# Every second expert's gate/up product as three fp32r products of high and low parts

## The chip, the cores and the metric

The kernel runs on one core of one Trainium2 chip. The metric is the device time of one execution in microseconds (us). Three timed runs gave 374.32, 376.07 and 376.82, median 376.07.

## The reference, cut to what matters

The block is a gated cross-attention followed by a mixture of experts, on x of shape (16, 128, 256), that is 2048 tokens of 256 elements, in float32:

```
x = x + tanh(g_xattn) * long_convolution_attention(ctx, ctx, layernorm(x))
x = x + tanh(g_ffn) * ffn(layernorm(x))
# in ffn: 32 experts, top 4 of them per token, at most 128 tokens per expert, F = 176
g = einsum('ech,ehf->ecf', buf, w_gate)
u = einsum('ech,ehf->ecf', buf, w_up)
y = einsum('ecf,efh->ech', silu(g) * u, w_down)
out = sum over a token's experts of its weight * y  +  a shared dense expert (FS = 704)
```

For one expert gate and up together are a product of 128 tokens x 256 by 256 x 352, down is 128 x 176 by 176 x 256.

## The kernel before, in words

The first half (to about 180 us) is the convolution and the routing; it writes each token's row four times into a table in memory, sorted by expert. The shared dense expert is cut into 40 units, put between other work by a table of places; its gate and up units already work with high and low parts, `swgu` and `xnT`, in type fp32r (`split_product`, L941 to L947). The last nine units (31 to 39, `UNITS_EXPERT`, L45) are placed in the first nine experts.

Then come the 32 experts, in one software pipeline written out by hand. TensorE's order in iteration e (L1122 to L1131) is: transpose the rows of expert e+3 (`x_tr`, L1085), gate and up of e+2 in one product (`gate_up_e`, L1094), transpose the activations of e+1 (`a_tr`, L1104), down of e (`down_e`, L1113), and for e below 9 a unit of the shared expert. ScalarE does in iteration e `e_silu(e)` (L591), `e_xT(e+2)` (L584, two instructions that bring the transposed rows from PSUM to SBUF with the scale `wn`), and silu of the shared unit. VectorE does `e_act(e+2)` (L865, silu times up), `e_aT(e+1)` (L871), `e_yout(e)` (L877, L878: the result times the token's weight), and the use of the shared unit. GpSimd sends each expert's result to memory with an add (L440), into three accumulators, of which the experts from 24 on use two, and the last two experts use accumulator 0; an add waits for the add before it into the same accumulator. At the end SyncE loads the accumulators (`load_sum`, L315), VectorE adds them to x (L896) and SyncE writes the output (L324).

Each engine executes its list in order, so an instruction that waits holds all that stand behind it. The waits are on semaphores: for instance `e_gu` counts finished gate/up products, `e_y` finished down products. The experts' weights come through a ring of 16 slots (`NW`), 5 of which (`NPRE`) are filled while the convolution still uses the rest of the memory; a slot is filled again by SyncE after the down product of the expert given by `PACE` (L302).

Of the kernel before, what the change touches and what calls it, by code (L numbers as in the profile page):

```python
# [6 lines left out]
F32R = mybir.dt.float32r  # L7
BF16 = mybir.dt.bfloat16
U32 = mybir.dt.uint32
ALU = mybir.AluOpType  # L10
# [3 lines left out]
P = 128  # L14
# [16 lines left out]
KPAD = 384  # L31
KVR = 8
HPARTS = 4
NPRE, NW, NX, NO = 5, 16, 8, 8
CLOSE, TAIL = 24, 2

FAR = 1.0e6
# [10 lines left out]
def flamingo_block(nc, x, ctx_in, g_xattn, g_ffn, ssm_kernel, ssm_D, w_norm, w_router, w_gate, w_up,  # L48
# [5 lines left out]
    with ExitStack() as stack:  # L54
        def sb(name, shape, dt=F32):
            return stack.enter_context(nc.sbuf_tensor(name, shape, dt))
# [62 lines left out]
        wr = sb("wr", [P, 2, NR])  # L119
        rows = sb("rows", [P, 2, GB, ROW])  # L120

        wsg = sb("wsg", [P, 2])
        wn = sb("wn", [P, 2])
        ident = sb("ident", [P, P])
# [71 lines left out]
        def y_out(e):  # L196
# [5 lines left out]
            oT_done x1_half x1_ready powed nb_ready coef_ready xn_ready base_ready xn_tr xnT_f xnT_high xnT_low  # L202
            lg_done topk_ready ix_done exp_done m_ready rank_done rank_used dst_ready rows_ready
            gate_done up_done silu_done act_ready down_done down_used dve pool
            e_tr e_xT e_gu e_silu e_act e_atr e_aT e_y e_yout fin_add""".split()
        s = {n: sem(n) for n in names}
        x_sem = [sem(f"x_in{g}") for g in range(G)]
        ctx_sem = [sem(f"ctx_in{i}") for i in range(GB)]
# [29 lines left out]
        def _(sp):  # L238
# [37 lines left out]
            def weights(e):  # L276
                w = e % NW
                for j, src in enumerate((w_gate, w_up)):
                    sp.dma_start(wgu[w][:, j], src[e].rearrange("(p c) f -> p c f", c=2)).then_inc(gu_sem[w], 16)
                sp.dma_start(wd[w], w_down[e].rearrange("(p c) f -> p c f", c=2)).then_inc(wd_sem[w], 16)  # L280
# [18 lines left out]
                sp.wait_ge(disp_sem[t], 16 * GB * K)  # L299
            for e in range(NX):  # L300
                load_xe(e)
            PACE = [e + 3 * e // 4 for e in range(E - NW)]  # L302
            for e in range(E):
                for j in range(E - NW):
                    if PACE[j] == e:
                        sp.wait_ge(s["e_y"], e + 1)
                        weights(j + NW)
                if e + NX < E:
                    sp.wait_ge(s["e_yout"], e + 1)
                    load_xe(e + NX)  # L310
# [134 lines left out]
        def _(act_e):  # L445
# [133 lines left out]
            def e_xT(e):  # L579
                act_e.wait_ge(s["e_tr"], e + 1)  # L580
                if e >= 2:
                    act_e.wait_ge(s["e_gu"], e - 1)
                for c in range(2):
                    ins = act_e.activation(xeT[:, e % 2, c, :], xt_out(e)[:, c * P:(c + 1) * P], ACT.Copy, scale=wn[:, c:c + 1])  # L584
                ins.then_inc(s["e_xT"], 1)

            def e_silu(e):
                act_e.wait_ge(s["e_gu"], e + 1)
# [1 line left out]
                    act_e.wait_ge(s["e_act"], e - 1)  # L590
                act_e.activation(sge[:, e % 2, :], gu_out(e)[:, 0:F], ACT.Silu).then_inc(s["e_silu"], 1)  # L591

            e_xT(0)
            e_xT(1)
            for e in range(E):
                e_silu(e)
                if e + 2 < E:
                    e_xT(e + 2)
                if 1 <= e <= len(UNITS_EXPERT):
                    silu(UNITS_EXPERT[e - 1])  # L600

        @block.vector
        def _(dve):
# [269 lines left out]
            def e_yout(e):  # L873
                if e >= NO:
# [3 lines left out]
                dve.tensor_scalar(ye[:, e % NO, :], y_out(e), xe[:, e % NX, L + e:L + e + 1], None, ALU.mult  # L878
                                  ).then_inc(s["e_yout"], 1)

            e_act(0)
            e_act(1)
            e_aT(0)
            for e in range(E):
                if e + 2 < E:
                    e_act(e + 2)
                if e + 1 < E:
                    e_aT(e + 1)
                e_yout(e)
                if e < len(UNITS_EXPERT):  # L890
                    use(UNITS_EXPERT[e])
# [14 lines left out]
        def _(pe):  # L906
# [179 lines left out]
                ins.then_inc(s["e_tr"], 1)  # L1086

            def gate_up_e(e):
                pe.wait_ge(gu_sem[e % NW], 32 * (e // NW) + 32)
                pe.wait_ge(s["e_xT"], e + 1)  # L1090
                if e >= 2:
                    pe.wait_ge(s["e_act"], e - 1)
                for c in range(2):
                    ins = pe.matmul(gu_out(e), xeT[:, e % 2, c, :], wgu[e % NW][:, :, c, :], start=(c == 0), stop=(c == 1))  # L1094
                ins.then_inc(s["e_gu"], 1)

            def a_tr(e):
# [58 lines left out]
```

## Time and profile before

| what | value |
|---|---|
| median of three runs | 376.07 us |
| profiled execution, its own time | 374.07 us |
| its span | 372.3 us |
| TensorE (PE) busy | 295.9 us, 79% |
| VectorE (DVE) busy | 220.7 us, 59% |
| ScalarE (ACT) busy | 105.0 us, 28% |
| GpSimd (POOL) busy | 200.3 us, 54% |
| mean granted TensorE clock | 0.92 of full |

PE is TensorE's matmuls and PEld its weight loads. A start time is in us from the start of the span. The profile records matmuls as pipelined: each one's length contains the way through the array, so what a matmul costs in a stream is the distance between two starts, not its length. An fp32 matmul of the program stands as two matmuls in the trace.

### The profile page before, as it was taken

Reading aid. Unit: us, or ns where it says so; the run is one execution under the profiler, and the core shown is the slowest. Engines: PE = TensorE matmul, PEld = TensorE weight load, DVE = VectorE, ACT = ScalarE, POOL = GpSimd, SP = SyncE. Lnnn points to the kernel's source line nnn. Section 1 sums busy time; section 2 is a strip of 40 time slices with the busy share of each in tenths; the row PEclk is TensorE's granted clock in tenths of the full one; section 3 lists DMA queues with packets and bytes.
Section 4 is the critical chain, followed back from the end, with each engine's and each line's share of the span. In section 5 each row is a group of like instructions: output and inputs, shape, how many; then the busy total and the mean of one; then the engine's idle time right before and its main releaser. Section 6 shows DMA issues by size and latency. Waiting matters only on the chain.

```text
span 372.3 us, 4817 instructions
## 1 busy us (share of the span) xinstructions
PE 295.9 (79%) x1472; PEld 244.2 (66%) x1472; DVE 220.7 (59%) x564; ACT 105.0 (28%) x260; POOL 200.3 (54%) x228
## 2 busy tenths in 40 slices
PE   2879286599999989984986989999999999995000
PEld 1778286588898778964674866687677777773000
DVE  3469869996979977899236221133333445447462
ACT  2234025512465003540254100333212333340000
POOL 2882965928589686846834770032421655663300
PEclk9989699989999999996969899999999999999555
DMA  5999999912011120102993004055546799999868
GB/s 173 284 316 322 287 386 379 259 35 82 32 65 48 42 86 32 64 30 64 275 248 95 1 2 127 8 154 104 123 86 148 163 244 232 245 200 252 239 190 288
DMA packets 53384, 59.63 MB, mean 160 GB/s; under 512 B 6730, under 2 KB 48966, under 8 KB 53360
## 3 DMA queue, kind: packets, MB, share of 16 engines
q1 hardware_dynamic: 44576, 49.34, 43.7%
q0 software_dynamic: 7680, 8.95, 12.7%
q10 hardware_dynamic: 1104, 1.05, 0.9%
q8 instruction: 12, 0.20, 0.2%
q14 instruction: 12, 0.10, 0.1%
HBM read 36.83 MB, written 27.21 MB: 172 GB/s over the span
## 4 chain that ended last, share of the span: by engine, by line
PE 32%; DMA 19%; DVE 19%; issue 14%; POOL 10%; SPq 2%; ACT 2%; POOLq 0%; DVEq 0%; ACTq 0%
DMA expert_sum<-arena,ide 14%; PE pg L946 6%; PE pu L946 5%; POOL expert_sum L440 5%; PE Y L934 3%; PE Y L935 3%; PE Y L936 3%; DVE arena L676 3%; PE pu L975 3%; POOL dispatched L370 3%; DMA wn<-in_L_ffn_w_norm_dram 2%; DVE arena L668 2%; PE pm L1011 2%; POOL swgu_low L402 2%; PE pg L975 2%
## 5 line engine op out<-in xcount | busy, mean ns | idle before, releaser
L440 POOL DMA_INDIRECT expert_sum<-arena,ide x32 | 49.6, 1550 | 77.6 <-DVE arena L878 68.2
L370 POOL DMA_INDIRECT dispatched<-rows,dsu x64 | 63.7, 995 | 33.3 <-issue 19.1
L360 POOL TENSOR_TENSOR arena<-arena 128x256 f32<-128x256 f32 x96 | 56.5, 624 | 2.0 <-ACT arena L454 1.6
L934 PE MATMUL Y<-arena 128*128 128x192 f32 x128 | 35.5, 361 | 19.9 <-DVE arena L668 10.1
L865 DVE TENSOR_TENSOR arena<-arena,Y 128x176 f32<-128x176 f32 x32 | 10.8, 338 | 50.2 <-ACT arena L591 50.2
L934 PEld LDWEIGHTS Y<-arena 128*128 128x128 f32 x128 | 23.6, 207 | 23.9 <-issue 13.4
L676 DVE TENSOR_REDUCE arena<-arena 128x128 f32<-128x1024 f32 x32 | 38.8, 1211 | 0.1
L935 PE MATMUL Y<-arena 128*128 128x192 f32 x128 | 34.1, 351 | 0.0
L936 PE MATMUL Y<-arena 128*128 128x192 f32 x128 | 33.4, 345 | 0.0
L482 ACT ACTIVATE silu<-pg 128x512 f32<-128x512 f32 x20 | 11.9, 595 | 71.3 <-PE pg L946 71.3
L584 ACT ACTIVATE arena<-Y,wn 128x128 f32<-128x128 f32 x64 | 20.0, 364 | 40.5 <-PE Y L1085 40.4
L1094 PE MATMUL Y<-arena 128*128 128x352 f32 x88 | 29.8, 461 | 0.0
L975 PE MATMUL pg<-swd,act 128*128 128x256 f32 (+1 forms) x96 | 25.7, 412 | 1.5 <-DVE act L688 1.5
L686 DVE TENSOR_TENSOR act<-silu,pu 128x512 f32<-128x512 f32 x20 | 13.7, 683 | 22.0 <-PE pu L946 17.7
L975 PE MATMUL pu<-swd,act 128*128 128x256 f32 (+1 forms) x96 | 25.8, 413 | 0.0
L935 PEld LDWEIGHTS Y<-arena 128*128 128x128 f32 x128 | 25.0, 208 | 0.0
L936 PEld LDWEIGHTS Y<-arena 128*128 128x128 f32 x128 | 24.9, 208 | 0.0
L975 PEld LDWEIGHTS pg<-swd,act 128*128 128x128 f32 (+1 forms) x96 | 18.2, 202 | 7.6 <-issue 5.4
L946 PE MATMUL pg<-xnT_high,swgu_high 128*128 128x512 f32 x48 | 21.5, 448 | 1.6 <-DVE x_sb L694 1.6
L975 PEld LDWEIGHTS pu<-swd,act 128*128 128x128 f32 (+1 forms) x96 | 18.5, 203 | 5.9 <-issue 3.6
L896 DVE TENSOR_TENSOR x_sb<-x_sb,shared 128x512 f32<-128x512 f32 x24 | 15.9, 689 | 10.3 <-DMA shared<-expert_sum 10.2
L668 DVE TENSOR_TENSOR arena<-Y,arena 128x512 f32<-128x512 f32 x32 | 21.8, 680 | 0.0
(148 smaller groups left out, 597.5 us busy)
## 6 DMA issues: line engine op xcount, KB each, us to landing
expert_sum<-zrow SPq DMA_DIRECT2D x3, 2176.0 KB, 16.9
shared<-expert_sum SPq DMA_DIRECT2D x24, 256.0 KB, 5.6
dispatched<-zrow SPq DMA_DIRECT2D x1, 4624.0 KB, 22.3
arena<-dispatched SPq DMA_DIRECT2D x32, 144.5 KB, 3.4
arena<-in_L_ffn_w_gate_dram SPq DMA_DIRECT2D x22, 176.0 KB, 3.4
arena<-in_L_ffn_w_up_dram SPq DMA_DIRECT2D x22, 176.0 KB, 4.7
arena<-in_L_ffn_w_down_dram SPq DMA_DIRECT2D x22, 176.0 KB
arena<-taps SPq DMA_DIRECT2D x4, 512.0 KB, 5.9
```

Of the source, the lines that this page charges most:

```text
L360: ins = pool.tensor_tensor(o[:, :, blk], i0, i1, ALU.mult)
L370: pool.indirect_dma_start(buf, bass.IndirectOffsetOnAxis(ap=dsu[:, t % 2, j:j + 1], axis=0), rows[:, t % 2, j // K, :], None, bounds_check ...
L440: pool.indirect_dma_start(accs[a], bass.IndirectOffsetOnAxis(ap=ide[:, e % NO:e % NO + 1], axis=0), ye[:, e % NO, :], None, compute_op=ALU ...
L584: ins = act_e.activation(xeT[:, e % 2, c, :], xt_out(e)[:, c * P:(c + 1) * P], ACT.Copy, scale=wn[:, c:c + 1])
L668: dve.tensor_tensor(z[:, :, :, 4:8], y[:, :, 1:3].rearrange("l e a r t -> l e (a r) t"), qs[1].broadcast_to([P, 16, 8, 4]), ALU.mult).then ...
L676: dve.tensor_reduce(oT[:, g % 2, :, 2 * HD * p:2 * HD * (p + 1)].rearrange("l e (a j) -> l a e j", a=2), Z[:, p % 2].rearrange("l (a e) j ...
L934: pe.matmul(yv[:, 0], TT[:, h, P:L], kvv[:, 0], start=True, stop=True)
L935: pe.matmul(yv[:, 1], TT[:, h, 0:P], kvv[:, 0], start=True, stop=False)
L936: ins = pe.matmul(yv[:, 1], TT[:, h, P:L], kvv[:, 1], start=False, stop=True)
L946: ins = pe.matmul(out_, swgu[a][:, c, col:col + P], xnT[b][:, gs % 2, c, :], start=(k == 0), stop=(k == n - 1))
L975: ins = pe.matmul(down_out(b), act[0:w, j, b * S:(b + 1) * S], swd[0:w, j, :], start=(j == 0), stop=(j == NJ - 1))
L1094: ins = pe.matmul(gu_out(e), xeT[:, e % 2, c, :], wgu[e % NW][:, :, c, :], start=(c == 0), stop=(c == 1))
```

## The change

For odd experts gate/up is no longer one fp32 product of `xeT` by the weights. ScalarE copies the transposed rows and the weights into fp32r tiles (`xs[HI]`, `we[HI]`), VectorE subtracts these from the originals into `xs[LO]`, `we[LO]`, and TensorE sums high x high, high x low and low x high, for each of the two halves of the 256 rows: six fp32r matmuls in place of four fp32 ones as the trace counts them. Even experts are as before. `xs` and `we` exist once each. To make room the ring has 14 slots, 3 of them filled early, and `PACE` has another rule. The pieces of the diff are, in order: the sizes and tiles, SyncE, ScalarE's `e_xT` and its new functions and loop, VectorE's new functions and loop, and TensorE's `gate_up_e`.

```diff
-NPRE, NW, NX, NO = 5, 16, 8, 8
+NPRE, NW, NX, NO = 3, 14, 8, 8
...
+        we = [sb("we_" + n, [P, 2, 2 * F], F32R) for n in ("low", "high")]
+        xs = [sb("xe_" + n, [P, 2, CAP], F32R) for n in ("low", "high")]
...
-            PACE = [e + 3 * e // 4 for e in range(E - NW)]
+            PACE = [e + e // 2 for e in range(E - NW)]
             for e in range(E):
                 for j in range(E - NW):
                     if PACE[j] == e:
                         sp.wait_ge(s["e_y"], e + 1)
+                        sp.wait_ge(s["e_w_low"], (e + 1) // 2)
                         weights(j + NW)
...
+                    if e % 2:
+                        act_e.wait_ge(s["e_x_low"], e // 2)
...
+            def e_x_high(e):
+                act_e.wait_ge(s["e_xT"], e + 1)
+                if e >= 2:
+                    act_e.wait_ge(s["e_gu"], e - 1)
+                act_e.activation(xs[HI][:], xeT[:, e % 2], ACT.Copy).then_inc(s["e_x_high"], 1)
+
+            def e_w_high(e):
+                act_e.wait_ge(gu_sem[e % NW], 32 * (e // NW) + 32)
+                if e >= 2:
+                    act_e.wait_ge(s["e_gu"], e - 1)
+                act_e.activation(we[HI].rearrange("p c (w f) -> p c w f", w=2), wgu[e % NW].rearrange("p w c f -> p c w f"), ACT.Copy
+                                 ).then_inc(s["e_w_high"], 1)
...
+            e_w_high(1)
             e_xT(0)
             e_xT(1)
+            e_x_high(1)
             for e in range(E):
                 e_silu(e)
                 if e + 2 < E:
                     e_xT(e + 2)
+                    if e % 2:
+                        e_x_high(e + 2)
+                        e_w_high(e + 2)
                 if 1 <= e <= len(UNITS_EXPERT):
                     silu(UNITS_EXPERT[e - 1])
...
+            def e_w_low(e):
+                dve.wait_ge(s["e_w_high"], e // 2 + 1)
+                dve.tensor_tensor(we[LO].rearrange("p c (w f) -> p c w f", w=2), wgu[e % NW].rearrange("p w c f -> p c w f"),
+                                  f32(we[HI][:]).rearrange("p c (w f) -> p c w f", w=2), ALU.subtract).then_inc(s["e_w_low"], 1)
+
+            def e_x_low(e):
+                dve.wait_ge(s["e_x_high"], e // 2 + 1)
+                dve.tensor_tensor(xs[LO][:], xeT[:, e % 2], f32(xs[HI][:]), ALU.subtract).then_inc(s["e_x_low"], 1)
+
+            e_w_low(1)
+            e_x_low(1)
             e_act(0)
             e_act(1)
             e_aT(0)
             for e in range(E):
                 if e + 2 < E:
                     e_act(e + 2)
+                if e % 2 == 0 and e + 3 < E:
+                    e_x_low(e + 3)
+                    e_w_low(e + 3)
                 if e + 1 < E:
                     e_aT(e + 1)
                 e_yout(e)
...
+                if e % 2:
+                    pe.wait_ge(s["e_w_low"], e // 2 + 1)
+                    pe.wait_ge(s["e_x_low"], e // 2 + 1)
+                    n = len(PARTS) * 2
+                    for k in range(n):
+                        a, b = PARTS[k // 2]
+                        ins = pe.matmul(gu_out(e), xs[a][:, k % 2, :], we[b][:, k % 2, :], start=(k == 0), stop=(k == n - 1))
```

The order of the instructions on ScalarE around one even and one odd expert late in the loop; L591 is silu and L584 the copy of the transposed rows. Before:

```order
L591 ACTIVATE arena<-Y 128x176 [waits e_act,e_gu]
L584 ACTIVATE arena<-Y,wn 128x128 [waits e_gu,e_tr]
L584 ACTIVATE arena<-Y,wn 128x128
L591 ACTIVATE arena<-Y 128x176 [waits e_act,e_gu]
L584 ACTIVATE arena<-Y,wn 128x128 [waits e_gu,e_tr]
```

Changed, where these are L609 and L589, and L596 and L602 are the new copies of the rows and of the weights:

```order
L609 ACTIVATE arena<-Y 128x176 [waits e_act,e_gu]
L589 ACTIVATE arena<-Y,wn 128x128 [waits e_x_low,e_gu,e_tr]
L589 ACTIVATE arena<-Y,wn 128x128
L596 ACTIVATE xe_high<-arena 128x256 [waits e_gu,e_xT]
L602 ACTIVATE we_high<-arena 128x704 [waits e_gu,gate_up_weights_in9]
L609 ACTIVATE arena<-Y 128x176 [waits e_act,e_gu]
```

The two copies for odd expert e stand behind the rows of e and ahead of the silu of e-1.

The same place on VectorE. Before (L865 silu times up, L871 the copy of the transposed activations, L877 and L878 the result):

```order
L865 TENSOR_TENSOR arena<-arena,Y 128x176 [waits e_atr,e_silu]
L871 COPY arena<-pm 88x256 [waits e_y,e_atr]
L877 CAST ide<-arena 128x1 [waits e_y,added0]
L878 TENSOR_SCALAR arena<-Y,arena 128x256
L865 TENSOR_TENSOR arena<-arena,Y 128x176 [waits e_atr,e_silu]
```

Changed, where these are L888, L894, L900 and L901:

```order
L888 TENSOR_TENSOR arena<-arena,Y 128x176 [waits e_atr,e_silu]
L911 TENSOR_TENSOR xe_low<-arena,xe_high 128x256 [waits e_x_high]
L906 TENSOR_TENSOR we_low<-arena,we_high 128x704 [waits e_w_high]
L894 COPY arena<-pm 88x256 [waits e_y,e_atr]
L900 CAST ide<-arena 128x1 [waits e_y,added0]
```

The two subtractions for odd expert e stand behind silu times up of e-1 and ahead of the copy of the activations of e-2.

TensorE in the changed loop, around the gate/up of an odd expert (L1134) and of an even one (L1139); L1122 transposes rows, L1149 activations, L1158 is down:

```order
L1122 MATMUL Y<-ident,arena 128x128 x2
L1134 MATMUL Y<-we_high,xe_high 128x352 x2
L1134 MATMUL Y<-we_low,xe_high 128x352 x2
L1134 MATMUL Y<-we_high,xe_low 128x352 x2
L1149 MATMUL pm<-ident,arena 88x128 x2
L1158 MATMUL Y<-arena 128x256 x2
L1122 MATMUL Y<-ident,arena 128x128 x2
L1139 MATMUL Y<-arena 128x352 x2
L1149 MATMUL pm<-ident,arena 88x128 x2
L1158 MATMUL pd<-arena 128x256 x2
```

The order of the stages is the one of before; only the products of the odd expert are others.

## Rows read from the trace of the kernel before

**Rows 1.** Windows of 288 to 333 us; the columns stand in the row above.

```profile
core 0: us, PE busy (x) PEld busy (x) DVE busy (x) ACT busy (x) POOL busy (x), PEclk, DMA share, GB/s
288.00:333.00 45.00, 45.00 (x218) 35.02 (x217) 21.91 (x73) 16.98 (x54) 27.04 (x18) 1.00 0.93 213
```

**Rows 2.** Timeline of one expert's period: start us, us, engine, line, operation.

```profile
297.95 0.39 PE L1085 MATMUL Y<-ident,arena 128*128 128x128 f32 x2
298.18 1.35 PE L1094 MATMUL Y<-first_slots,arena 128*128 128x352 f32 x4
298.38 0.63 ACT L584 ACTIVATE arena<-Y,wn 128x128 f32<-128x128 f32 x2 [0.99 <-PE Y L1085]
...
299.36 0.38 PE L1104 MATMUL pm<-ident,arena 128*88 128x128 f32 x2
...
299.56 0.32 ACT L591 ACTIVATE arena<-Y 128x176 f32<-128x176 f32 x1 [0.56 <-PE Y L1094]
299.58 1.03 PE L1113 MATMUL pd<-arena 88*128 88x256 f32 x4
299.91 0.34 DVE L865 TENSOR_TENSOR arena<-arena,Y 128x176 f32<-128x176 f32 x1 [1.15 <-ACT arena L591]
300.17 0.41 DVE L871 COPY arena<-pm 88x256 f32<-88x256 f32 x1
...
300.45 0.39 PE L1085 MATMUL Y<-ident,arena 128*128 128x128 f32 x2
```

**Rows 3.** Groups of ScalarE by line and form: busy us, mean ns, idle before.

```profile
L584 ACT ACTIVATE arena<-Y,wn 128x128 f32<-128x128 f32 x64 | 20.0, 364 | 40.5 <-PE Y L1085 40.4
L507 ACT ACTIVATE xnT_high<-xnT 128x512 fp32r<-128x512 f32 x8 | 4.6, 620 | 0.0
L539 ACT ACTIVATE swgu_high<-shared 128x1408 fp32r<-128x1408 f32 x2 | 2.6, 1378 | 0.0
```

**Rows 4.** Groups of VectorE by line and form.

```profile
L668 DVE TENSOR_TENSOR arena<-Y,arena 128x512 f32<-128x512 f32 x32 | 21.8, 680 | 0.0
L665 DVE TENSOR_TENSOR arena<-Y,arena 128x256 f32<-128x256 f32 x32 | 13.3, 416 | 11.9 <-PE Y L936 11.6
```

**Rows 5.** Timeline: fp32r products of the shared expert.

```profile
212.25 0.39 PE L946 MATMUL pg<-xnT_high,swgu_high 128*128 128x512 f32 x1
...
216.10 0.39 PE L946 MATMUL pg<-xnT_high,swgu_low 128*128 128x512 f32 x1
...
229.99 0.48 DVE L694 SCALAR_TENSOR_TENSOR x_sb<-pu,sgf,x_sb 128x256 f32<-128x256 f32 x1 [2.50 <-PE pu L975]
...
230.73 0.47 PE L946 MATMUL pg<-xnT_high,swgu_high 128*128 128x512 f32 x1 [0.78 <-DVE x_sb L694]
...
231.04 0.39 PE L946 MATMUL pg<-xnT_low,swgu_high 128*128 128x512 f32 x1
```

**Rows 6.** Timeline: experts 3 and 7, beside units of the shared expert.

```profile
242.80 0.34 DVE L865 TENSOR_TENSOR arena<-arena,Y 128x176 f32<-128x176 f32 x1 [3.93 <-ACT arena L591]
...
243.37 1.35 PE L1094 MATMUL Y<-first_slots,arena 128*128 128x352 f32 x4
...
262.98 0.59 ACT L484 ACTIVATE silu<-pg 64x512 f32<-64x512 f32 x1 [3.04 <-PE pg L946]
...
264.76 0.43 PE L1104 MATMUL pm<-ident,arena 128*88 128x128 f32 x2 [0.40 <-DVE arena L871]
```

**Rows 7.** Chain that ended last, pieces in order of time: start us, us, what.

```profile
326.50 4.47 DMA expert_sum<-arena,ide
...
332.21 6.02 DMA expert_sum<-arena,ide
...
338.97 4.83 DMA expert_sum<-arena,ide
```

**Rows 8.** Timeline of VectorE: the result of expert 28.

```profile
335.74 0.47 DVE L878 TENSOR_SCALAR arena<-pd,arena 128x256 f32<-128x256 f32 x1
```

**Rows 9.** Timeline of TensorE: a wait, and the matmuls behind it.

```profile
203.72 0.50 PE L946 MATMUL pu<-xnT_high,swgu_high 128*128 128x512 f32 x1 [2.55 <-DVE act L686]
...
204.87 0.63 PE L946 MATMUL pu<-xnT_low,swgu_high 128*128 128x512 f32 x1
```

More of the change, by code:

```diff
@@ L204, in flamingo_block @@
             gate_done up_done silu_done act_ready down_done down_used dve pool
-            e_tr e_xT e_gu e_silu e_act e_atr e_aT e_y e_yout fin_add""".split()
+            e_tr e_xT e_x_high e_x_low e_w_high e_w_low e_gu e_silu e_act e_atr e_aT e_y e_yout fin_add""".split()
         s = {n: sem(n) for n in names}
@@ L1088, in gate_up_e @@
             def gate_up_e(e):
-                pe.wait_ge(gu_sem[e % NW], 32 * (e // NW) + 32)
-                pe.wait_ge(s["e_xT"], e + 1)
                 if e >= 2:
                     pe.wait_ge(s["e_act"], e - 1)
-                for c in range(2):
-                    ins = pe.matmul(gu_out(e), xeT[:, e % 2, c, :], wgu[e % NW][:, :, c, :], start=(c == 0), stop=(c == 1))
+                if e % 2:
[5 more added lines that the diff above has]
+                        ins = pe.matmul(gu_out(e), xs[a][:, k % 2, :], we[b][:, k % 2, :], start=(k == 0), stop=(k == n - 1))
+                else:
+                    pe.wait_ge(gu_sem[e % NW], 32 * (e // NW) + 32)
+                    pe.wait_ge(s["e_xT"], e + 1)
+                    for c in range(2):
+                        ins = pe.matmul(gu_out(e), xeT[:, e % 2, c, :], wgu[e % NW][:, :, c, :], start=(c == 0), stop=(c == 1))
                 ins.then_inc(s["e_gu"], 1)
```

## The prediction

> **What bounds the kernel now.** I read the windows first. From 288 to 333 us, the experts that have no shared unit beside them, TensorE is busy for 45.00 of 45.00 us at the full clock, VectorE for 21.91 and ScalarE for 16.98 [rows 1]. The two have room on average. The timeline then shows one expert's period, 300.45 - 297.95 = 2.50 us, and that nothing on TensorE waits in it: row transposes 0.23, gate/up 1.18 (298.18 to 299.36), activation transposes 0.22, down 0.87 [rows 2]. So TensorE sets the pace of the experts. The chain of waits shows another bound at the very end: the adds into accumulator 0 (experts 24, 26, 28, 30, 31) follow one another, and the add of expert 28 starts at 338.97 [rows 7] though its result was ready at 335.74 + 0.47 = 336.21 [rows 8]. Some 2.6 us of TensorE's time is hidden there.
>
> **The change on TensorE.** Within a stream, fp32r matmuls of 512 columns start (216.10 - 212.25) / 17 = 0.2265 us apart, 18 starts being in that stretch [rows 5]. 160 columns fewer at 2.4 GHz are 0.067 less: 0.16 for 352 columns. Six cost 0.96 in place of 1.18, which is 0.22 less for each of 16 odd experts, 3.5 us in all. Bounds: 0.147, the columns alone at 2.4 GHz, and 0.227, the row of 512 unshortened. I take 0.16 since the small addition of the 512-column row is the nearest thing. By the Trainium skill, "TensorE: Matmul & The Clock Gate", section "Back-to-back issue gap", a matmul takes N/2.4 + 2.5 ns, 215.7 for 512; the trace does not agree, it shows 226.5. By that rule 352 columns would be 149 ns and my sum about 0.8 us smaller; I use the row.
>
> **The change on ScalarE and VectorE.** ScalarE's copies into fp32r take 620 ns for 512 and 1378 for 1408 elements [rows 3], 0.846 ns for each element: 0.78 us for the 704 of the weights, 0.40 for the 256 of the rows. VectorE's two-operand instructions take 416 ns for 256 and 680 for 512 [rows 4]: 0.88 us for 704, 0.42 for 256. Bounds for the 704: from below the 512-element rows as they are, 0.62 and 0.68, since more elements can't take less; from above a quarter more, 0.98 and 1.10, because the new ones read and write with strides and both operands come from SBUF, for which I have no row of this form. Neighbours overlap: two copies of 364 take 0.63 together, so 0.10 on ScalarE [rows 2, 3]; on VectorE L871 starts 0.26 after L865, which lasts 0.34, so 0.08 [rows 2]. Per two experts this adds about 1.0 us to ScalarE and 1.1 to VectorE, where 5.00 are to be had. On average it fits. It does not fit in order.
>
> **The walk through one pair.** The two copies for odd expert e+2 stand ahead of the silu of e+1, and the two subtractions behind silu times up of e+1 [the order in the part on the change]. Time 0 is the start of gate/up of odd e, which has waited:
> - TensorE: gate/up 1.07 (the first matmul behind a wait costs 0.31 at 512 columns [rows 5]; I take 0.27, then five of 0.16), activation transposes to 1.29, down to 2.16, row transposes of e+2 from 2.16.
> - ScalarE: rows of e+2 from 2.59 (0.43 behind the transposes' start, 297.95 to 298.38), done at 3.22; high rows from 3.25; high weights 0.30 later from 3.55; silu of e+1 0.68 later, 4.23. Its own input is there at 2.39 + 1.38 = 3.77 (gate/up start to silu, 298.18 to 299.56), so it is 0.46 late [rows 2].
> - VectorE: silu times up 0.35 later, 4.58; low rows 0.26 later, 4.84; low weights 0.34 later, 5.18, done at 6.06.
> - TensorE restarts gate/up of e+2 at 6.21. The 0.15 lie between the 0.03 from ScalarE to VectorE (299.56 + 0.32 to 299.91) [rows 2] and 0.26 behind three waits (229.99 + 0.48 to 230.73) [rows 5]; one of the two waits is over by then.
>
> TensorE's own work in the pair is 1.07 + 1.18 + 2 x (0.22 + 0.87 + 0.23) = 4.89. It stands 1.3 us before every odd gate/up. The pair takes 6.21 instead of 5.00: **+1.21 us**. With both `we` and `xs` single, nothing can be prepared further ahead.
>
> **How many pairs.** Experts 13, 15, ... 31 are ten such waits: +12.1. Experts 9 and 11 have a down unit of the shared expert in front, about 3 us, which covers it: -0.22 each for TensorE, and I count -0.2 for the two, as part is lost in switching types. At expert 3 the silu times up starts at 242.80; low rows 243.06, low weights 243.40 to 244.28, restart 244.43, where gate/up now starts at 243.37 [rows 6]: +1.06, less 0.11 for the shorter product, +0.95; expert 5 alike. At expert 7 silu of the half unit starts at 262.98 [rows 6]; silu of 6 0.49 later at 263.47, silu times up 263.82, low weights 264.42 to 265.30, restart 265.45, product to 266.52, where the next transposes now start at 264.76: +1.76. Expert 1: its weights are split ahead, the rows' two splits lie mostly behind gate/up of expert 0; estimate +0.4. Together 0.4 + 1.9 + 1.8 - 0.2 = 3.9, and with 12.1 TensorE ends **16.0 us** later.
>
> **What the end hides.** Result 28 is ready at 336.21 + 16.0, its add can go 0.2 later, at 352.4. The add before it into accumulator 0: result 26 comes 14.8 later than now, its add goes then and not earlier than its own result; now it goes at 332.21, about 0.6 behind that result, so at 346.4; it lands 6.02 or 4.47 later [rows 7], and the next goes 0.74 behind it (338.97 - 332.21 - 6.02): 353.2 or 351.6. I take 352.8, +13.8 against 338.97. From there on the adds, loads and outputs are as now.
>
> **Smaller edits.** 14 slots: the last weights are sent after expert 25 instead of 26, wanted earlier by one stage by ScalarE, while the pace is slower by a quarter. Nothing, or 1 us once. Three early slots in place of five: two experts' weights move behind the convolution, 50 us and more before their use; nothing. SyncE's wait for `e_w_low` is over when the down product of that expert is. The added wait of `e_xT` for `e_x_low` is for a subtraction finished a whole expert before. If ScalarE waited for late weights, silu of the expert before would wait too: that is the way in which the ring could hurt.
>
> **The sum.** 374.07 + 13.8 = 387.9 for the profiled execution. The median of the runs is 376.07, 2.0 above it, and by it the sum is 389.9. I predict **389**.
>
> **Range.** Lower bounds together: fp32r spacing 0.147 (-1), 704-element work at the 512 rows (-4.6), restart 0.03 (-1.3): 382. Upper ones: spacing 0.227 (+5), a quarter more (+4.5), restart 0.26 (+1.2): 399. The 80% range is 382 to 399.
>
> **Rivals.**
> 1. *The preparation is hidden, and TensorE's saving shows.* By the Trainium skill, "FP8 and Floating Point Precision", section "TensorE Precision Notes", true fp32 is four passes through the array, so three products should save a quarter. Rows 2 and 5 bear out the saving of 0.22 an expert. For it to show, the last subtraction must end before TensorE gets to the odd gate/up, at 4.89 instead of 6.21 in the walk: both 704-element instructions would have to take 1.3 us less of their 1.66 together. From that point on the kernel is faster: 3.5 us earlier, of which the adds of the end keep some; from 371 to 373 on the profile's scale, about 374. Against it stand the rows of both engines. Chance 4%; another 4% that most is hidden by an overlap I don't see and the time stays within 1%.
> 2. *The clock falls in the stalls.* TensorE stood for 2.55 us before 203.72, and at 204.87 a matmul takes 0.63 in place of 0.39, the lower level [rows 9]; here stalls are 1.3 us, but every 6 us. If it fell at each, the part of TensorE on the path, 1.07 + 0.22 + 0.87 = 2.16, doubles: +2.2 for each of ten pairs, 410; at every second one, 399. For it: the stalls recur. Against it: half the length, and long busy stretches between. 9%.
> 3. *fp32r with these operands runs like fp32* and the change does not do what it says: 0.295 a matmul (1.18 / 4), +0.8 an odd expert, +13 in all, 402. Against it rows 5. 2%.
>
> The forecast has 81%. Chance of faster by over 1% 0.03, within 1% 0.05, slower by over 1% 0.92; 1% is about what a measurement of this kernel can tell from no change.
>
> **What would show it.** Right: TensorE idle for 1.2 to 1.5 us before L1134 in nine or ten odd experts, released by L906; pairs of 6.2 us; L602 near 0.78 and L906 near 0.88; silu L609 of even experts directly behind L602; no waits at experts 9 and 11; PEclk full from 240 us to the last matmul. Wrong: gate/up of odd experts released by DMA (the ring), starts of L1134 0.2 apart or more, a PEclk below full in the loop, or a loop of about 110 us as now, which would mean that the walk's order does not bind.

## The result, and the profile after

| | before | changed |
|---|---|---|
| median of 10 runs (lowest to highest) | 372.96 us (369.18 to 376.82) | 385.53 us (382.54 to 386.63) |
| ratio, 95% interval | 1 | 1.0349 (1.0309 to 1.0390) |
| profiled execution, own time / span | 374.07 / 372.3 us | 384.65 / 382.9 us |
| mean granted TensorE clock | 0.92 | 0.925 |
| two experts of the late loop | 4.99 us | 6.12 us |

The changed kernel is 3.5% slower by the ratio, 3.4% or 12.6 us by the two medians. The spans differ by 10.6 only, because the profiled execution of the changed kernel reached the first gate/up of the experts at 233.28 us and that of before at 235.06. That is no gain of the change. The profiles of the experiments below, whose first half is the same work, reach it anywhere from 232.54 to 235.11. From that point to the end the two differ by 12.4 us (137.26 and 149.63), and I count from there where it matters.

The late experts first, as in [rows 1]: the same windows of the changed kernel.

```profile
core 0: us, PE busy (x) PEld busy (x) DVE busy (x) ACT busy (x) POOL busy (x), PEclk, DMA share, GB/s
288.00:333.00 45.00, 37.26 (x196) 31.32 (x195) 25.38 (x74) 20.90 (x60) 21.83 (x15) 1.00 0.89 206
```

TensorE is busy for 37.26 of 45 us where it was busy for all 45, at a full clock as before. VectorE and ScalarE are still far from full, with 25.38 and 20.90. So no engine is the bound here: something makes them wait for each other in turn. The waits of the changed kernel say which (engine, line, what it waited for, total us, times, longest):

```profile
PE Y L1134 <- DVE we_low L906: 15.3, 13, 2.3
```

Before, TensorE had no such wait in the late loop [rows 1]. Now it waits 13 times for the subtraction of the weights, 15.3 us in all: ten times about 1.11 us from expert 13 on, and before experts 3, 5 and 7. One pair in the timeline of the changed kernel (start us, us, engine, line, operation, in brackets the idle time and what ended it):

```profile
296.02 0.62 ACT L589 ACTIVATE arena<-Y,wn 128x128 f32<-128x128 f32 x2 [0.99 <-PE Y L1122]
296.68 0.42 ACT L596 ACTIVATE xe_high<-arena 128x256 fp32r<-128x256 f32 x1
297.00 0.77 ACT L602 ACTIVATE we_high<-first_slots 128x704 fp32r<-128x704 f32 x1
...
297.68 0.30 ACT L609 ACTIVATE arena<-Y 128x176 f32<-128x176 f32 x1
298.01 0.34 DVE L888 TENSOR_TENSOR arena<-arena,Y 128x176 f32<-128x176 f32 x1 [1.60 <-ACT arena L609]
298.09 0.39 PE L1122 MATMUL Y<-ident,arena 128*128 128x128 f32 x2
298.26 0.42 DVE L911 TENSOR_TENSOR xe_low<-arena,xe_high 128x256 fp32r<-128x256 f32 x1
...
298.60 0.89 DVE L906 TENSOR_TENSOR we_low<-first_slots,we_high 128x704 fp32r<-128x704 f32 x1
299.40 0.41 DVE L894 COPY arena<-pm 88x256 f32<-88x256 f32 x1
299.58 0.56 PE L1134 MATMUL Y<-we_high,xe_high 128*128 128x352 f32 x2 [1.11 <-DVE we_low L906]
...
299.99 0.48 PE L1134 MATMUL Y<-we_low,xe_high 128*128 128x352 f32 x2
300.30 0.49 PE L1134 MATMUL Y<-we_high,xe_low 128*128 128x352 f32 x2
300.63 0.38 PE L1149 MATMUL pm<-ident,arena 128*88 128x128 f32 x2
```

Read the rows of ScalarE and VectorE down: each follows the one above. ScalarE brings the rows (L589), copies them high (L596), copies the weights high (L602), and only then does the silu (L609) whose input had been there since about 297.2: 295.82, where that gate/up starts, and the 1.38 of [rows 2]. VectorE cannot use it before 298.01, and has idled 1.60 us for it, although the high parts that its next two instructions need were ready or nearly so. Then the low rows and the low weights, done at 298.60 + 0.89 = 299.49. TensorE, which had finished its transposes, starts gate/up at 299.58. It is one serial walk through two engines that were both half idle.

The new instructions, from the groups by line and form (busy us, mean ns, idle before), to be read beside [rows 3, 4]:

```profile
L906 DVE TENSOR_TENSOR we_low<-arena,we_high 128x704 fp32r<-128x704 f32 x13 | 11.5, 885 | 0.0
L602 ACT ACTIVATE we_high<-arena 128x704 fp32r<-128x704 f32 x13 | 10.1, 773 | 0.0
L911 DVE TENSOR_TENSOR xe_low<-arena,xe_high 128x256 fp32r<-128x256 f32 x16 | 6.7, 419 | 1.1 <-ACT xe_high L596 1.1
L596 ACT ACTIVATE xe_high<-arena 128x256 fp32r<-128x256 f32 x16 | 6.7, 417 | 0.5
```

And the end, from the chain that ended last (start us, us, what), which answers to [rows 7]:

```profile
343.56 7.00 DMA expert_sum<-arena,ide
...
351.31 3.83 DMA expert_sum<-arena,ide
...
355.88 4.80 DMA expert_sum<-arena,ide
...
361.43 5.67 DMA expert_sum<-arena,ide
```

The add of expert 28 goes at 351.31, where it went at 338.97. Counted from the first gate/up, as above, that is 118.03 and 103.91: +14.1. The span ends only 12.4 us later, so 1.7 us come back behind this add. The add of 28 takes 3.83 us, where it took 4.83 [rows 7], and the last one, of expert 31, takes 5.67 where before it took 7.15:

```profile
349.57 7.15 DMA expert_sum<-arena,ide
```

### The profile page after: what moved, and what is told of

The parts are those of the page before. It is cut to its first block, busy times and chain, and to the rows that moved or that the text cites. A ratio compares the mean times of both kernels' runs of the same rounds, so it can differ in the third digit from the quotient of the medians.

```text
span 382.9 us, 4993 instructions
## 1 busy us (share of the span) xinstructions
PE 294.4 (77%) x1504; PEld 247.5 (65%) x1504; DVE 238.6 (62%) x596; ACT 121.0 (32%) x292; POOL 200.5 (52%) x228
## 3 DMA queue, kind: packets, MB, share of 16 engines
q10 hardware_dynamic: 1104, 1.05, 0.8%
## 4 chain that ended last, share of the span: by engine, by line
PE 51%; DVE 21%; DMA 11%; issue 7%; POOL 5%; SPq 2%; ACT 2%; DVEq 0%; POOLq 0%; ACTq 0%
PE pg L983 7%; DMA expert_sum<-arena,ide 6%; PE pu L983 5%; PE Y L1139 4%; PE Y L1134 4%; PE pu L1012 4%; PE Y L971 3%; PE pd L1158 3%; PE pg L1012 3%; PE Y L1158 3%; PE Y L972 3%; DVE arena L699 3%; PE Y L973 3%; DVE we_low L906 3%; POOL dispatched L373 3%
## 5 line engine op out<-in xcount | busy, mean ns | idle before, releaser
L971 PE MATMUL Y<-arena 128*128 128x192 f32 x128 | 35.3, 361 | 19.0 <-DVE arena L691 10.1
L888 DVE TENSOR_TENSOR arena<-arena,Y 128x176 f32<-128x176 f32 x32 | 10.8, 338 | 50.8 <-ACT arena L609 50.8
L971 PEld LDWEIGHTS Y<-arena 128*128 128x128 f32 x128 | 23.5, 207 | 23.0 <-issue 13.4
L972 PE MATMUL Y<-arena 128*128 128x192 f32 x128 | 33.3, 344 | 0.0
L973 PE MATMUL Y<-arena 128*128 128x192 f32 x128 | 32.7, 339 | 0.0
L589 ACT ACTIVATE arena<-Y,wn 128x128 f32<-128x128 f32 x64 | 20.0, 363 | 34.1 <-PE Y L1122 34.0
L972 PEld LDWEIGHTS Y<-arena 128*128 128x128 f32 x128 | 24.8, 207 | 0.0
L973 PEld LDWEIGHTS Y<-arena 128*128 128x128 f32 x128 | 23.9, 200 | 0.0
L1134 PE MATMUL Y<-we_high,xe_high 128*128 128x352 f32 x32 | 9.0, 362 | 15.6 <-DVE we_low L906 15.3
```

The lines of the kernel that those rows point to most:

```text
L971: pe.matmul(yv[:, 0], TT[:, h, P:L], kvv[:, 0], start=True, stop=True)
L972: pe.matmul(yv[:, 1], TT[:, h, 0:P], kvv[:, 0], start=True, stop=False)
L973: ins = pe.matmul(yv[:, 1], TT[:, h, P:L], kvv[:, 1], start=False, stop=True)
L1134: ins = pe.matmul(gu_out(e), xs[a][:, k % 2, :], we[b][:, k % 2, :], start=(k == 0), stop=(k == n - 1))
```

## The experiments

The theory is the walk of the prediction: the order of the new instructions in the two lists makes TensorE wait, and neither their amount nor the ring of weights nor the fp32r products do. Against it stand: the ring of 14 slots costs part of it; the amount of new work costs it, in whatever order; only one of the two lists matters. "Pair" below is the period of two experts, from the ends of results 11 and 21, five pairs apart. "To the last result" is counted from the first gate/up of the experts.

| kernel | ratio (95%) | pair, us | to the last result, us |
|---|---|---|---|
| before | 1 | 4.99 | 106.0 |
| the change | 1.0349 (1.0309 to 1.0390) | 6.12 | 120.5 |
| e1_ring14 | 0.9997 (0.9971 to 1.0023) | 4.99 | 105.7 |
| e2_prep_only | 1.0178 (1.0148 to 1.0209) | 5.52 | 112.7 |
| e3_products_only | 0.9945 (0.9922 to 0.9968) | 4.78 | 103.0 |
| e4_early | 0.9948 (0.9917 to 0.9979) | 4.78 | 103.3 |
| e5_act_first | 1.0285 (1.0222 to 1.0348) | 5.67 | 115.9 |
| e6_dve_first | 1.0179 (1.0119 to 1.0239) | 5.71 | 112.5 |
| e7_low_twice | 1.0756 (1.0692 to 1.0820) | 6.92, most of them | 136.7 |
| e8_prep_aT | 1.0065 (1.0033 to 1.0097) | 4.99 | 107.2 |

### The ring alone (e1_ring14)

The kernel before with the change's ring and nothing else of it.

```diff
-NPRE, NW, NX, NO = 5, 16, 8, 8
+NPRE, NW, NX, NO = 3, 14, 8, 8
...
-            PACE = [e + 3 * e // 4 for e in range(E - NW)]
+            PACE = [e + e // 2 for e in range(E - NW)]
```

> The kernel before with the ring alone changed: 14 slots, 3 filled early, the new rule for refilling; no fp32r products of experts, no copies. Theory A (the added time is TensorE's wait for the last subtraction, and the ring costs nothing): ratio 1.00, pairs of experts of 5.0 us after the last shared unit, gate/up never released by a DMA for more than 1 us in all. Theory B (the ring gives back part: the profile of the changed kernel stood 1.8 us earlier from the start on): the start of the experts 1.8 us earlier than in the kernel before beside it, ratio 0.995. Theory C (fewer slots hurt through late weights): over 1% slower with gate/up released by DMA.

Measured: ratio 0.9997 (0.9971 to 1.0023), pair 4.99 us. In the windows of 288 to 333 us:

```profile
288.00:333.00 45.00, 45.00 (x218) 35.02 (x217) 21.91 (x73) 16.98 (x54) 26.37 (x18) 1.00 1.04 254
```

That is [rows 1] again: TensorE never idles. This profile reached the first gate/up at 232.54 us, 2.5 earlier than that of before, and still the interval excludes the 0.995 of theory B: an early start in one profile is scatter, not a gain. The ring has no part in the loss.

### The preparation without its use (e2_prep_only)

The change, with TensorE computing every expert in fp32; the parts are still made, and TensorE does not wait for them.

```diff
-                if e % 2:
+                if False:
                     pe.wait_ge(s["e_w_low"], e // 2 + 1)
```

> The changed kernel, but TensorE does gate/up of odd experts as one fp32 product again and waits for none of the parts; ScalarE and VectorE still make all of them, in the same order. Theory A (the wait of TensorE for the chain is the whole cost): pairs of 5.0 us, silu of even experts still about 0.5 us late behind the copy of the weights, which nothing on TensorE feels; ratio 1.00, at most 1.003. Theory B (the added 1.0 and 1.1 us of work per pair on ScalarE and VectorE delay TensorE by themselves, through silu and silu times up): pairs of 5.5 us or more, ratio 1.012 or more.

Measured: 1.0178 (1.0148 to 1.0209), pair 5.52 us. I had missed a path. TensorE has no wait for the parts here, and still loses 0.5 us in each pair. Pair and ratio are those that theory B named, but by another route than the silu and its product. The timeline of this kernel:

```profile
295.54 1.35 PE L1139 MATMUL Y<-first_slots,arena 128*128 128x352 f32 x4
...
295.82 0.88 DVE L906 TENSOR_TENSOR we_low<-first_slots,we_high 128x704 fp32r<-128x704 f32 x1
296.62 0.41 DVE L894 COPY arena<-pm 88x256 f32<-88x256 f32 x1
...
297.18 0.43 PE L1149 MATMUL pm<-ident,arena 128*88 128x128 f32 x2 [0.29 <-DVE arena L894]
```

Gate/up takes 1.18 in a stream [rows 2], so the activation transposes were due at 296.72. They start at 297.18, 0.46 later, because they need the copy of the activations before them (L894), and that copy stands on VectorE behind both subtractions. It is work of the expert itself, queued behind work that is for two experts later. So the change holds up TensorE in two ways. In the changed kernel the second is hidden in the first: L894 runs from 299.40 to 299.81, while gate/up, which waited for L906 directly in front of it, runs from 299.58, and the activation transposes are due at 300.63.

### The copy of the activations first (e8_prep_aT)

e2_prep_only with `e_aT` ahead of the two subtractions. The wait added for the high weights is over long before.

```diff
+                if e + 1 < E:
+                    e_aT(e + 1)
                 if e % 2 == 0 and e + 3 < E:
                     e_x_low(e + 3)
                     e_w_low(e + 3)
-                if e + 1 < E:
-                    e_aT(e + 1)
```

> The kernel of e2 (all parts are made, TensorE uses fp32 for all experts) with VectorE's copy of the transposed activations moved ahead of the two subtractions. Theory A' (formed on e2: its 0.52 us a pair are TensorE waiting in front of the activation transposes for that copy, which stood behind both subtractions): pairs of 5.0 us, no wait of L1149 for L894, ratio 1.00 to 1.004. Theory B (the added work on ScalarE and VectorE costs by itself): pairs of 5.3 us or more, ratio 1.01 or more.

Measured: 1.0065 (1.0033 to 1.0097), pair 4.99 us. The windows:

```profile
288.00:333.00 45.00, 45.00 (x217) 34.96 (x216) 29.75 (x88) 25.80 (x72) 26.26 (x17) 1.00 1.01 239
```

With the copy moved the pace is that of before, with VectorE at 29.75 and ScalarE at 25.80 us of 45. All the preparation is there and costs the late loop nothing. This is the second path, shown by its removal. The ratio is above the 1.004 expected. What is left, 1.2 us up to the last result, arises beside the units of the shared expert: result 9 comes 54.9 us behind the first gate/up here and 53.7 before. The timeline of this kernel has one wait there that the kernel before has not, in front of a down unit of the shared expert:

```profile
266.29 0.69 DVE L712 TENSOR_TENSOR act<-silu,pg 64x512 f32<-64x512 f32 x1
...
267.12 3.02 PE L1013 MATMUL pg<-swd,act 128*128 128x256 f32 x12 [0.99 <-DVE act L712]
```

Before, the same two stood at:

```profile
265.10 0.69 DVE L688 TENSOR_TENSOR act<-silu,pg 64x512 f32<-64x512 f32 x1
...
265.94 3.02 PE L975 MATMUL pg<-swd,act 128*128 128x256 f32 x12
```

From the first gate/up the down unit starts at 32.01 us here and at 30.88 before, 1.13 later. L712 uses a unit of the shared expert, and in VectorE's list it too stands behind the two subtractions. So the rest has the form of the second path once more: work that TensorE needs next, queued behind work that is for later.

### The products without the preparation (e3_products_only)

Odd experts use the six fp32r matmuls with the parts of expert 1; the copies and subtractions of all others and the waits for them are gone.

```diff
-                    if e % 2:
-                        e_x_high(e + 2)
-                        e_w_high(e + 2)
...
-                if e % 2 == 0 and e + 3 < E:
-                    e_x_low(e + 3)
-                    e_w_low(e + 3)
```

> The changed kernel with the six fp32r matmuls of odd experts, whose parts are made for expert 1 alone (every later odd expert multiplies expert 1's parts, so its output is not the reference's); ScalarE and VectorE do no more than before. It shows what the products themselves save. Theory A: pairs of 0.96 + 1.18 + 2 x 1.31 = 4.76 us, TensorE ends 3.5 us earlier against the start of the experts, of which the adds into accumulator 0 at the end keep 1 to 2.5; ratio 0.991 to 0.998. Rival (fp32r after fp32 pays for each switch of type): pairs of 4.9 us or more, ratio 1.00.

Measured: 0.9945 (0.9922 to 0.9968), pair 4.78 us. The timeline of TensorE:

```profile
298.10 0.39 PE L1113 MATMUL Y<-ident,arena 128*128 128x128 f32 x2
298.25 0.57 PE L1128 MATMUL Y<-we_high,xe_high 128*128 128x352 f32 x2
298.65 0.48 PE L1128 MATMUL Y<-we_low,xe_high 128*128 128x352 f32 x2
298.97 0.49 PE L1128 MATMUL Y<-we_high,xe_low 128*128 128x352 f32 x2
299.30 0.38 PE L1143 MATMUL pm<-ident,arena 128*88 128x128 f32 x2
```

The products save 0.21 us a pair (0.22 predicted), 3.0 us up to the last result. Of that 0.55% of the time remains, 2.0 us; I put the rest down to the adds at the end, which no run here takes apart. Gate/up takes 1.05 us here (298.25 to 299.30) and the row transposes ahead of it 0.15 (298.10 to 298.25), where they are 1.18 and 0.23 in [rows 2]. This is the most that the change can give on TensorE.

### Only ScalarE's order (e5_act_first)

The change, with the copy of the weights moved ahead of the rows on ScalarE.

```diff
+                    if e % 2:
+                        e_w_high(e + 2)
                     e_xT(e + 2)
                     if e % 2:
                         e_x_high(e + 2)
-                        e_w_high(e + 2)
```

> The changed kernel with ScalarE's copy of the weights alone moved ahead of the rows of the same expert; VectorE's list as in the changed kernel. Theory A (a walk through both lists, each link costing what the trace shows): the silu of the even expert is no longer 0.46 us late, all links behind it follow; pairs of 6.12 - 0.46 = 5.66 us, the ten pairs behind the shared units gain 4.6 us, experts 3, 5 and 7, where silu of the shared unit is the first link, gain nothing; ratio 1.022. Theory B (ScalarE's late silu is the only cause of the wait): waits before odd gate/up below 0.3 us, pairs of 5.0 or less, ratio 1.005 or less.

Measured: 1.0285 (1.0222 to 1.0348), pair 5.67 us. The wait that was 15.3 us is now:

```profile
PE Y L1135 <- DVE we_low L907: 10.8, 13, 2.3
```

0.45 us of each pair is gone, the time by which the silu was late (0.46 in the walk), and no more. The subtraction of the weights still ends the wait. The last result comes 4.5 us earlier than in the change, for the 4.6 expected, but the ratio is above the expected 1.022: of the 4.5 us only 3.1 are left at the end of the span.

### Only VectorE's order (e6_dve_first)

The change, with the subtractions ahead of silu times up on VectorE, the weights first.

```diff
-                if e + 2 < E:
-                    e_act(e + 2)
                 if e % 2 == 0 and e + 3 < E:
-                    e_x_low(e + 3)
                     e_w_low(e + 3)
+                    e_x_low(e + 3)
+                if e + 2 < E:
+                    e_act(e + 2)
```

> The changed kernel with VectorE's two subtractions alone moved ahead of silu times up of the even expert, weights first; ScalarE's list as in the changed kernel. Theory A: low weights start right behind the high ones at 4.34 of the pair, low rows 0.80 later, 0.42 long, restart 0.10 later: pairs of 5.66 us; beside shared units the chain no longer starts at a silu, and the waits of experts 3, 5 and 7 (0.85, 0.86, 2.35 us in the changed kernel) go below 0.3. Ratio 1.010 to 1.015, so better than the same move on ScalarE. Theory B (the place on VectorE does not matter, since all links run one behind the other anyway): ratio 1.03 or more.

Measured: 1.0179 (1.0119 to 1.0239), pair 5.71 us. The timeline:

```profile
299.86 0.77 ACT L602 ACTIVATE we_high<-arena 128x704 fp32r<-128x704 f32 x1
...
300.67 0.89 DVE L906 TENSOR_TENSOR we_low<-arena,we_high 128x704 fp32r<-128x704 f32 x1 [1.40 <-ACT we_high L602]
...
301.47 0.42 DVE L911 TENSOR_TENSOR xe_low<-arena,xe_high 128x256 fp32r<-128x256 f32 x1
...
302.04 0.56 PE L1134 MATMUL Y<-we_high,xe_high 128*128 128x352 f32 x2 [0.70 <-DVE xe_low L911]
```

Silu and its product are out of the path. It is now the rows, their high copy, the high copy of the weights, and the two subtractions. VectorE idles 1.40 us for the copy. So each list alone gives 0.41 to 0.45 of the 1.34 us that lie between 6.12 and 4.78. The rest does not come from either alone. The ratio is above the 1.010 to 1.015 expected, as the pair is above 5.66. It is 0.011 better than that of e5_act_first at nearly the same pair, because it does better in the first ten experts: result 9 comes at 53.2 us instead of 57.0.

### Both orders, an expert earlier (e4_early)

The change with three moves: the copy of the weights directly behind the silu of e, the subtraction of the weights behind the results of the expert before, the subtraction of the rows ahead of silu times up.

```diff
 # ScalarE
                 e_silu(e)
                 if e + 2 < E:
+                    if e % 2:
+                        e_w_high(e + 2)
                     e_xT(e + 2)
                     if e % 2:
                         e_x_high(e + 2)
-                        e_w_high(e + 2)
 # VectorE
+            e_w_low(3)
             for e in range(E):
-                if e + 2 < E:
-                    e_act(e + 2)
                 if e % 2 == 0 and e + 3 < E:
                     e_x_low(e + 3)
-                    e_w_low(e + 3)
+                if e + 2 < E:
+                    e_act(e + 2)
...
+                if e % 2 and e + 4 < E:
+                    e_w_low(e + 4)
```

> The changed kernel with only the order of the two weight instructions moved: ScalarE copies the weights of odd expert e+2 right behind silu of e, ahead of the rows, and VectorE subtracts them an expert earlier, ahead of the low rows and of silu times up of e+1. The same work, complete and with the same result. Theory A (the place in the two lists is what costs, not the work): by the walk the high weights run from 1.5 to 2.3 us behind the start of gate/up of e, the low weights from 2.8 to 3.7, the low rows end at 4.1, before TensorE gets there at 4.76: no wait, pairs of 4.8 us, ratio as of the products alone, 0.991 to 0.999. Theory B (VectorE and ScalarE have too little room once the order is right): waits of 0.3 us or more stay before odd gate/up, ratio 1.005 or more.

Measured: 0.9948 (0.9917 to 0.9979), median 370.59 us against 372.24 of the kernel before beside it, pair 4.78 us. The timeline:

```profile
295.62 0.78 ACT L602 ACTIVATE we_high<-arena 128x704 fp32r<-128x704 f32 x1
...
296.72 0.63 ACT L589 ACTIVATE arena<-Y,wn 128x128 f32<-128x128 f32 x2 [0.31 <-PE Y L1125]
297.02 0.88 DVE L907 TENSOR_TENSOR we_low<-arena,we_high 128x704 fp32r<-128x704 f32 x1
297.38 0.42 ACT L596 ACTIVATE xe_high<-arena 128x256 fp32r<-128x256 f32 x1
...
297.82 0.42 DVE L912 TENSOR_TENSOR xe_low<-arena,xe_high 128x256 fp32r<-128x256 f32 x1
...
298.93 0.57 PE L1137 MATMUL Y<-we_high,xe_high 128*128 128x352 f32 x2
```

Nothing is left out and every instruction of the change is there; VectorE is even busier in these windows (33.75 of 45 us) than in the changed kernel, since more experts pass. The parts are ready at 298.24 and gate/up starts, without a wait, at 298.93. The pair is that of e3_products_only, which makes no parts. So the whole loss of the change was its order. Whether the two moves of the sections before would do together, without the subtraction an expert earlier, was not tried. This version beats both kernels: 4% below the change, 0.5% below before, with an interval that excludes 1. Why the gain is so small can be seen in its profile: the last result comes 2.7 us earlier than before, but the add of expert 28 only 0.7 (337.60 - 234.38 = 103.2 against 103.9), as the add before it took 6.93 us.

### One suspected cost doubled (e7_low_twice)

The change, with the subtraction of the weights made a second time into a tile that nobody reads, ahead of the one that counts.

```diff
+                if e > 1:
+                    dve.tensor_tensor(twice[:].rearrange("p c (w f) -> p c w f", w=2), wgu[e % NW].rearrange("p w c f -> p c w f"),
+                                      f32(we[HI][:]).rearrange("p c (w f) -> p c w f", w=2), ALU.subtract)
```

> The changed kernel with the subtraction of the weights done twice by VectorE for experts from 3 on, the first time into a tile that nobody reads. Theory A (the subtraction lies whole on the path of every waiting odd expert): pairs of 6.12 + 0.80 = 6.92 us, 13 experts by 0.80 us make 10.4 us, ratio 1.063. Theory B (TensorE's pace or the adds at the end hide part of it): ratio below 1.05.

Measured: 1.0756 (1.0692 to 1.0820). From one waiting gate/up to the next there are 6.92 us six times in a row (307.44 to 348.98), as expected: one subtraction more is 0.80 us more for each pair, all of it on the path. But the ratio is higher than expected (1.063), and three pairs are longer: 8.54 and 8.14 us from the waiting gate/up at 298.90 and at 348.98 to the next, and 8.53 between the results 27 and 29, 4.4 us more than three times 6.92. The windows show the granted clock at the first:

```profile
282.00:299.00 17.00, 15.09 (x74) 11.85 (x73) 8.93 (x22) 5.85 (x17) 5.50 (x4) 1.00 0.60 130
299.00:303.00 4.00, 4.00 (x15) 3.42 (x16) 1.38 (x7) 0.32 (x1) 1.55 (x1) 0.57 0.84 202
303.00:348.00 45.00, 32.61 (x169) 26.93 (x167) 27.46 (x72) 19.77 (x55) 20.08 (x13) 1.00 0.79 176
```

and the timeline of TensorE the matmuls in it, and the stalls behind which it fell or did not:

```profile
298.90 0.56 PE L1138 MATMUL Y<-we_high,xe_high 128*128 128x352 f32 x2 [1.91 <-DVE we_low L910]
299.30 0.75 PE L1138 MATMUL Y<-we_low,xe_high 128*128 128x352 f32 x2
299.85 0.79 PE L1138 MATMUL Y<-we_high,xe_low 128*128 128x352 f32 x2
...
307.44 0.56 PE L1138 MATMUL Y<-we_high,xe_high 128*128 128x352 f32 x2 [1.91 <-DVE we_low L910]
...
348.98 0.56 PE L1138 MATMUL Y<-we_high,xe_high 128*128 128x352 f32 x2 [1.91 <-DVE we_low L910]
```

Behind a stall of 1.91 us the clock fell to about half (0.57 over these four us, which is the level of 1.2 GHz for most of them): starts are 0.55 apart where they are 0.31 to 0.33 in the change. The same happened behind the stall that ends at 348.98 (0.66 from 349 to 354), about the last wait (0.72 from 362 to 368) and with expert 7, which waits 3.15 us (0.72 from 267 to 273). Behind the stalls of the same 1.91 us that end at 307.44 and at five later places up to 342.06 it did not. Up to the last result this kernel loses 16.2 us against the change (136.7 and 120.5). 13 subtractions of 0.80 are 10.4 of them, the three long pairs 4.4, and expert 7 about 1.4, as results 4 and 5 are 3.57 us apart here and 2.20 in the change. The three add up to 16.2: what the expectation lacked is the clock, and not a longer path. Rival 2 of the prediction can happen in this program. The change stays clear of it, with its stalls of 1.11 and also with the one of 2.35 us before expert 7: its clock is 1.00 in all windows from 234 to 350 us.

## Why the prediction was right, and where its steps were off

The prediction was 389, with 382 to 399; the median is 385.5. Of the 3.5 us between them 3.1 are the base: the prediction added to 376.07, the median of three runs, and that of ten is 372.96. On the profile's own scale the sum of the prediction was 387.9 and the profiled execution took 384.65; of the 3.2 less, 1.8 are its early start of the experts. The forecast mechanism, TensorE waiting in each odd expert for the subtraction of the weights, is the one that acts. The prediction did not have a second path, nor the way in which the end hides time. By its steps:

- **fp32r spacing, 0.16 for 352 columns.** Three pairs of products start at 0.41, 0.31 and 0.33 us from each other and the next stage. Behind the first that is 0.155 to 0.165 each. Gate/up behind its wait takes 299.58 to 300.63, 1.05 us (1.07 predicted). The prediction had put what exceeds six times 0.16 down to the wait. That is not so: e3_products_only takes the same 1.05 without a wait, while its row transposes ahead are 0.08 shorter than those of before. The saving is 0.21 a pair by e3_products_only (0.22). The rule of the Trainium skill, "TensorE: Matmul & The Clock Gate", section "Back-to-back issue gap", N/2.4 + 2.5 ns for an isolated matmul, would make 149 ns; the measured spacing of 155 to 165 ns is above it, as it was at 512 columns.
- **The four new instructions.** 773, 417, 885 and 419 ns, for 0.78, 0.40, 0.88 and 0.42. The straight line through the rows of other sizes held, and my upper bound for strides and for two operands from SBUF was not needed.
- **The walk.** Silu directly behind the copy of the weights, 0.46 us late: confirmed by the timeline and by e5_act_first, which took away this step and gained 0.45. TensorE waited 1.11 us before each odd gate/up instead of 1.3, just under the 1.2 to 1.5 that the prediction had named as its sign, and the pair took 6.12 instead of 6.21. The step that was mis-sized is the restart: from the end of L906 at 299.49 to 299.58 are 0.09 to 0.10, where I took 0.15; with the product 0.02 shorter, 0.07 of the 0.09 are accounted for.
- **The units' experts.** Experts 3 and 5: idle 0.85 and 0.86 (1.06 predicted); expert 7: 2.35, which made the result of expert 5 another 1.45 us late, for the 1.76 of the prediction; experts 9 and 11: no wait, as predicted. Result 9, which comes behind gate/up of expert 11, came 3.3 us later, 57.0 against 53.7, for the 3.9 of the prediction.
- **TensorE's end.** +14.5 us to the last result (106.0 to 120.5), for +16.0. This is the largest miss: ten pairs at 0.09 less are 0.9, and the other 0.6 lie in the experts up to 11.
- **The end hides.** From the last result to the end of the span were 31.3 us and are now 29.1: 2.1 us are hidden, for 2.2 predicted. +12.4 remain, for +13.8. The size agrees by luck, as the way is another. The prediction had all 2.2 hidden up to the add of expert 28 and everything behind it "as now". That add went 14.1 us later while the last result came 14.5 later, so only 0.4 was hidden there; the add of expert 26 ahead of it took 7.00 us, where the prediction had 6.02 or 4.47. The other 1.7 came behind it, as the adds of 28 and 31 took 1.00 and 1.48 less than before and that of 30 took 0.51 more. These are the times of single transfers in two executions.
- **Ring and early slots, "nothing".** Shown by e1_ring14. No gate/up of the changed kernel waits for a DMA.
- **"On average it fits."** It does, by e8_prep_aT and e4_early. But I had looked only at what waits for the new instructions, and not at what is queued behind them. That is the second path, over the copy of the activations. It cost nothing in the change because the first is longer; it would have made a wrong forecast for a kernel that only mended the first, as it did for e2_prep_only. The rest in e8_prep_aT is of the same kind.
- **Rivals.** Rival 1 (preparation hidden, the saving shows, about 374 by its working) is what e4_early makes of it: 370.6 median, by moving instructions, not by an overlap I had not seen. By four passes for true fp32, as the Trainium skill has it ("FP8 and Floating Point Precision", "TensorE Precision Notes"), three would bring gate/up from 1.18 to 0.89, an estimate. Measured, it falls by 0.21 to 0.97. An fp32 matmul of the trace costs 0.295 (1.18 / 4), twice the 0.147 of the columns alone, and an fp32r matmul about 0.16, so each of the six costs some 0.01 more than a pass; why is not shown. Rival 2 did not occur in the change and did in e7_low_twice, at four places; at the three of the late loop the lower clock cost 1.2 to 1.6 us a pair, where I had put 2.2. Rival 3 (fp32r like fp32) is excluded by e3_products_only.

What stays open: why the clock fell behind some stalls of 1.91 us and not behind others, nor behind the 2.35 us before expert 7 of the change, and how much of the gain the end hides in the mean of many executions.

## What to carry to other kernels

Busy shares of 40 to 60% say that new work fits, but not where: walk the serial path through the in-order lists once with each new instruction in its place, and ask both who waits for it and what is queued behind it. Preparation for a later step belongs behind the instruction that the bounding engine needs next, and ahead of any idle time of its own engine; here three moved calls made 3.5% slower into 0.5% faster. Mending one of two engines' lists gave a third of the gain in the late pairs each, so a single move that helps little does not refute the theory.

## What the runs showed of the hardware that I had not expected

- A strided three-dimensional operand of 704 elements cost no more than a straight one: 773 ns on ScalarE (straight line 0.78 us), 885 ns on VectorE with both operands in SBUF (0.88).
- TensorE restarted 0.09 to 0.10 us behind the end of the subtraction it waited for (299.49 to 299.58). The first two fp32r matmuls of a gate/up take 0.40 to 0.41 us to the start of the third, 0.08 more than the next two; they do so behind a wait and without one (298.25 to 298.65 in e3_products_only, 298.93 on in e4_early), so this is not a price of the wait.
- Stalls of 1.11 us every 6.12 us left the granted clock at 1.00, and so did one of 2.35 us; with stalls of 1.91 every 6.92 us it fell three times in the late loop of one execution and cost 4.4 us there.
